# Mix stage written out state by state, with the next sequence's preparation between the states

**Profile.** How to read it: one execution, slowest core, us unless ns; L and a number is a source line. 1 busy time by engine, 2 the same in 40 slices (tenths; PEclk the granted TensorE clock), 3 DMA queues, 4 the chain that set the end, 5 groups by cost and what they waited for, 6 DMA issues and landing times. The chain is left out here.

```text
span 1649.6 us, 16239 instructions
## 1 busy us (share of the span) xinstructions
PE 1254.3 (76%) x4360; PEld 599.0 (36%) x4387; DVE 1364.8 (83%) x1541; ACT 944.9 (57%) x1523; POOL 1219.4 (74%) x709
## 2 busy tenths in 40 slices
PE   3577787768788687786646689888987988898564
PEld 1232333324243332333225534353434434343323
DVE  2388888888898888889968689969997997899766
ACT  3566675765758566674624555564556555555474
POOL 5579788796987969789948369747883976697331
PEclk9699999898998989999986799999999989998877
DMA  4311010120102011020024100000000000000001
GB/s 66 108 52 51 1 77 26 54 68 0 78 33 78 26 52 52 0 78 26 0 93 164 33 1 0 1 1 0 0 0 0 0 0 0 1 0 0 9 1 38
DMA packets 26307, 52.40 MB, mean 32 GB/s; under 512 B 14392, under 2 KB 20288, under 8 KB 21376
## 3 DMA queue, kind: packets, MB, share of 16 engines
q1 hardware_dynamic: 25472, 50.12, 8.8%
q0 software_dynamic: 768, 1.57, 0.6%
HBM read 49.85 MB, written 1.84 MB: 31 GB/s over the span
## 5 line engine op out<-in xcount | busy, mean ns | idle before, releaser
L618 ACT ACTIVATE ps<-delta,A_tok 128x512 f32<-128x512 f32 x384 | 257.4, 685 | 139.0 <-DVE decay L929 87.9
L414 POOL TENSOR_TENSOR dbu<-xdt,arena 128x1536 f32<-128x1536 f32 x86 | 303.7, 3532 | 0.1
L482 POOL TENSOR_TENSOR dbu<-xdt,delta 128x512 f32<-128x512 f32 x192 | 243.8, 1284 | 41.7 <-ACT delta L779 38.5
L1354 PE MATMUL ps<-arena,ident 128*128 128x512 f32 x512 | 266.6, 646 | 10.0 <-DVE arena L934 10.0
L771 ACT ACTIVATE ps<-delta,A_mix 128x512 f32<-128x512 f32 x192 | 131.9, 687 | 196.9 <-DVE hs L1137 175.9
L1137 DVE TENSOR_TENSOR_SCAN hs<-ps,dbu 128x512 f32<-128x512 f32 x192 | 220.9, 1206 | 16.2 <-issue 16.2
L1477 PE MATMUL ps<-xdt,arena 128*128 128x512 f16 (+1 forms) x412 | 162.2, 394 | 55.1 <-DVE h L1126 25.2
L489 POOL TENSOR_TENSOR zs<-zs,decay 128x1024 f32<-128x1024 f32 x64 | 150.7, 2354 | 24.7 <-DVE decay L1142 14.9
L929 DVE TENSOR_TENSOR_SCAN hs<-ps,dbu 128x512 f32<-128x512 f32 x129 | 148.6, 1203 | 19.1 <-ACT ps L618 12.0
L1478 PE MATMUL ps<-xdt,arena 128*128 128x512 f16 (+1 forms) x412 | 161.6, 392 | 0.0
L1479 PE MATMUL ps<-xdt,arena 128*128 128x512 f16 (+1 forms) x412 | 161.4, 392 | 0.0
(11 more groups left out here) (239 smaller groups left out, 2422.0 us busy)
## 6 DMA issues: line engine op xcount, KB each, us to landing
arena<-b_scratch SPq DMA_DIRECT2D x32, 1024.0 KB, 4.7
xdt<-in_L_attn_W_in SPq DMA_DIRECT2D x3, 1536.0 KB, 7.0
decay<-in_L_attn_W_in SPq DMA_DIRECT2D x3, 1536.0 KB, 6.4
out<-h SPq DMA_DIRECT2D x4, 384.0 KB, 2.6
arena<-in_L_tok_in_proj_w SPq DMA_DIRECT2D x2, 576.0 KB, 6.1
zs<-in_L_ffn_w_in SPq DMA_DIRECT2D x1, 768.0 KB, 9.3
arena<-in_L_tok_out_proj_w SPq DMA_DIRECT2D x2, 288.0 KB, 4.2
decay<-in_L_attn_W_in SPq DMA_DIRECT2D x1, 576.0 KB, 4.2
```

The lines of the kernel that those rows point to most:

```text
L414: g.tensor_tensor(dbu_slot(i), xdt_t, row.to_broadcast([P, NC, T]), ALU.mult).then_inc(s("dbu_done"), 1)
L482: g.tensor_tensor(dbu[:, n % 2, c, :], xdt_m[:, c, :], b_m[:, c, :], ALU.mult).then_inc(s("m_dbu_done"), 1)
L618: A(bank(decay_bank(n, c)), delta2[:, it % 2, c, :], ACT.Exp, scale=A_tok[:, it // SEQS, c, n:n + 1]).then_inc(s("decay_ready"), 1)
L1354: last = mm(bank(c), ident[:, :], prod[:, n % 2, c, :], start=False, stop=n == NS - 1)
```

**Timings so far.**

- time, median of 3: 1652.44 us
- the profiled execution: 1651.36 us, span 1649.6 us
- TensorE busy: 1254.3 us (76%)
- VectorE busy: 1364.8 us (83%)
- ScalarE busy: 944.9 us (57%)
- GpSimd busy: 1219.4 us (74%)
- mean granted TensorE clock: 0.898 of full speed

**Computes.**

```python
p = jnp.einsum('bld,od->blo', xn, W_in)          # xn: layer norm of the tokens
z = p[..., :D]
u = p[..., D:2 * D]
dth = p[..., 2 * D:2 * D + R]
Bpar = p[..., 2 * D + R:2 * D + R + D * N].reshape(B, L, D, N)
Cpar = p[..., 2 * D + R + D * N:].reshape(B, L, D, N)
u = (causal_conv(u, conv_w) + conv_b)            # 4 taps
dt = jnp.clip(softplus(einsum('blr,dr->bld', dth, W_dt) + dt_bias), DT_MIN, DT_MAX)
dA = jnp.exp(dt[..., None] * A)
dBu = (dt * u)[..., None] * Bpar
def step(h, inp):
    dA_t, dBu_t, C_t = inp
    h = dA_t * h + dBu_t
    return (h, (C_t * h).sum(-1))
y = scan(step) + u * Dskip
g = y * jax.nn.silu(z)
g = g * jax.lax.rsqrt((g * g).mean(-1, keepdims=True) + 1e-06) * norm_w + einsum('bld,md->blm', x, W_res)
return jnp.einsum('bld,md->blm', g, W_out)
```

**Change tried.** The loop over sequences is written out: a running state number u counts 0 to 63 through all four sequences. While the states of sequence b run, its own z projection, the finish of sequence b-1 and the preparation of sequence b+1 are issued between the states, at fixed states n, on every engine. They share one PSUM bank (MB, bank 2), one after the other; the B projections use two banks (0 and 1) in place of three. On VectorE `middle` stands between a state's scans and its product with C, `after` behind the products. The taps of the convolution go from GpSimd (third chunk) and VectorE to VectorE alone, reading PSUM, with the first tap on ScalarE. The softplus is done in pieces by chunk: parts on ScalarE, VectorE and GpSimd. The statistics of the layer norm are taken once for all 16 token tiles ahead of the Mix weights, and ScalarE applies them. The skip term goes to ScalarE; reciprocals of square roots become exponentials of logarithms. VectorE's drains inside a state give way to waits on semaphores. The core of the diff (the functions not shown are the bodies of the calls, one operation or one chunk each):

```diff
+            def softplus_rest(nx, n):
+
+                if n in (9, 10, 11):
+                    softplus_lost(nx, n - 9)
+                if n in (11, 12, 13):
+                    softplus_total(nx, n - 11)
+
+            def delta_u_product(nx):
+                if nx >= 1:
+                    pool.wait_ge(s("m_dbu_done"), NC * NS * nx)
                 for c in range(NC):
...
+                    pool.wait_ge(s("m_delta_ready"), NC * nx + c + 1)
+                    last = g.tensor_tensor(xdt_m[:, c, :], delta_m[:, nx % 2, c, :], y_m[:, nx % 2, c, :], ALU.mult)
+                last.then_inc(s("m_xdt_ready"), 1)
+                pool.wait_ge(s("m_xdt_ready"), nx + 1)
+
+            for n in range(9, 14):
+                softplus_rest(0, n)
+            delta_u_product(0)
+            for c in range(NC):
+                dbu_product(0, c)
+            for u in range(UNITS):
+                b, n = divmod(u, NS)
+                if n == NS - 1 and b + 1 < SEQS:
+                    delta_u_product(b + 1)
+                if u + 1 < UNITS:
+                    for c in range(NC):
+                        dbu_product(u + 1, c)
+                if b + 1 < SEQS:
+                    softplus_rest(b + 1, n)
+                add_head(u)
+            pool.drain()
...
+            def first_tap(nx, c, bk):
+                act.wait_ge(s("m_u_done"), NC * nx + c + 1)
+                A(y_m[:, nx % 2, c, :], bank(bk), ACT.Identity, scale=cw_mix[:, c, K - 1:K], bias=cb_mix[:, c:c + 1]).then_inc(s("m_u_copied"), 1)
+
+            def softplus_in(nx, c, bk):
+                act.wait_ge(s("m_dtp_done"), NC * nx + c + 1)
+                A(m_e[:, c, :], bank(bk), ACT.Abs, bias=dtb_mix[:, c:c + 1])
+                A(delta_m[:, nx % 2, c, :], bank(bk), ACT.Relu, bias=dtb_mix[:, c:c + 1]).then_inc(s("m_dtp_copied"), 1)
...
+            def square(e):
+                act.wait_ge(s("m_gated"), e + 1)
+                A(zs_m, y_m[:, e % 2], ACT.Square).then_inc(s("m_squared"), 1)
+
...
+            def early(b, n):
+                nx = b + 1 if b + 1 < SEQS else None
+                if n == 0 and nx:
+                    copy_x(nx, 0, MB)
+                if n == 1 and nx:
+                    x_high(nx)
+                if n == 2 and b >= 1:
+                    inverse_rms(b - 1)
+                if n == 5 and nx:
+                    softplus_in(nx, 2, MB)
+                if n in (6, 7, 8) and nx:
+                    first_tap(nx, n - 6, MB)
+                if n == 10 and nx:
+                    normal_tokens(nx)
+                if n == 11 and nx:
+                    copy_hln(nx, 0, MB)
+                if n in (13, 14) and b + 2 < SEQS:
+                    spread_tokens(b + 2, (2 * n - 26, 2 * n - 25))
+
+            def late(b, n):
+                nx = b + 1 if b + 1 < SEQS else None
+                if n == 0 and nx:
+                    copy_x(nx, 1, MB)
+                if n == 1 and b >= 1:
+                    square(b - 1)
+                if n == 2 and nx:
+                    copy_dth(nx, MB)
+                if n in (3, 4) and nx:
+                    softplus_in(nx, n - 3, MB)
+                if n == 5 and nx:
+                    softplus_exp()
+                if n in (6, 7, 8):
+                    copy_z(b, n - 6)
+                if n == 6 and nx:
+                    softplus_one_plus()
+                if n == 7 and nx:
+                    softplus_log(nx, (0, 1))
+                if n == 8 and nx:
+                    softplus_log(nx, (2,))
+                if n == 9:
+                    silu_z()
+                if n == 11 and nx:
+                    copy_hln(nx, 1, MB)
...
+            for u in range(UNITS):
+                b, n = divmod(u, NS)
+                if n == 0:
+                    skip_term(b)
+                more = u + 1 < UNITS
+                if more:
+                    copy_b(u + 1, 0)
+                decays(u, 2)
+                if more:
+                    copy_b(u + 1, 1)
+                    decays(u + 1, 0)
+                early(b, n)
+                if more:
+                    copy_b(u + 1, 2)
+                    decays(u + 1, 1)
+                late(b, n)
+            square(SEQS - 1)
+            inverse_rms(SEQS - 1)
...
+            def taps_mix(nx, c, bk):
+                dve.wait_ge(s("m_u_copied"), NC * nx + c + 1)
+                y = y_m[:, nx % 2, c, :]
+                for k in range(K - 2, -1, -1):
+                    late = K - 1 - k
+                    last = v.scalar_tensor_tensor(y[:, late:], bank(bk, n=T - late), cw_mix[:, c, k:k + 1], y[:, late:], ALU.mult, ALU.add)
+                    if k > 0:
+                        dve.drain()
+                last.then_inc(s("m_taps_done"), 1)
+
+            def softplus_part(nx, cs):
+                for c in cs:
+                    dve.wait_ge(s("m_logs"), NC * nx + c + 1)
+                    v.scalar_tensor_tensor(m_l[c], m_u[:, c, :], 1.0, m_l[c], ALU.subtract, ALU.subtract).then_inc(s("m_part"), 1)
+
...
+            def gate(e):
+                dve.wait_ge(s("m_zs_ready"), e + 1)
+                dve.wait_ge(s("m_head_added"), NS * (e + 1))
+                dve.wait_ge(s("m_tail_used"), NS * (e + 1))
+                y = y_m[:, e % 2]
+                v.tensor_tensor(y, y, zs_m, ALU.mult).then_inc(s("m_gated"), 1)
...
+            def scan(u, c):
+                i = NC * u + c
+                dve.wait_ge(s("m_decay_ready"), i + 1)
+                dve.wait_ge(s("m_dbu_done"), i + 1)
+                if u >= 1 and c != 1:
+                    dve.wait_ge(s("m_head_used" if c == 0 else "m_tail_ready"), u)
+                v.tensor_tensor_scan(hs[:, c, :], m_decay_bank(i), dbu[:, u % 2, c, :], 0.0, ALU.mult, ALU.add).then_inc(s("m_scan_done"), 1)
+
...
+            def middle(b, n):
+                nx = b + 1 if b + 1 < SEQS else None
+                if n in (3, 4) and b >= 1:
+                    add_out(b - 1, n - 3)
+                if n in (6, 7, 8) and nx:
+                    taps_mix(nx, n - 6, MB)
+                if n in (8, 9) and nx:
+                    softplus_part(nx, ((0, 1), (2,))[n - 8])
+                if n in (12, 13) and nx:
+                    add_residual(nx, n - 12, MB)
+
+            def after(b, n):
+                nx = b + 1 if b + 1 < SEQS else None
+                if n == 0 and b >= 1:
+                    gate(b - 1)
+                if n == 1 and nx:
+                    x_low(nx)
+                if n == 5 and b >= 1:
+                    ffn_stats(b - 1)
+                if n == 14 and nx:
+                    clip_delta(nx)
+
...
+            for u in range(UNITS):
+                b, n = divmod(u, NS)
+                scan(u, 0)
+                if u >= 1:
+                    add_tail(u - 1)
                 for c in range(1, NC):
...
+                    scan(u, c)
+                middle(b, n)
+                head_product(u)
+                tail_product(u)
+                after(b, n)
+            add_tail(UNITS - 1)
+            gate(SEQS - 1)
...
+            def b_rows(u, c):
+                i = NC * u + c
+                if i >= 2:
+                    pe.wait_ge(s("m_b_copied"), i - 1)
+                if u % NS == 0 and c == 0:
+                    pe.wait_ge(s("m_low"), u // NS + 1)
+                wide(m_b_bank(i), b_tile(u % NS, c), u // NS).then_inc(s("m_b_done"), 1)
+
+            def c_rows(u, c):
+                if u >= 1 and c == 0:
+                    pe.wait_ge(s("m_head_used"), u)
+                if u >= 1 and c == NC - 1:
+                    pe.wait_ge(s("m_tail_used"), u)
+                wide(m_c_bank(c), c_tile(u % NS, c), u // NS).then_inc(s("m_c_done"), 1)
+
+            def between(b, n):
+
+                nx = b + 1 if b + 1 < SEQS else None
+                if n == 0 and nx:
+                    pe.wait_ge(s("m_res_added"), 2 * nx)
+                    turn_x(nx, 0, MB)
+                if n == 2 and b >= 1:
+                    if nx:
+                        pe.wait_ge(s("m_x_copied"), 2 * nx + 2)
+                    else:
+                        pe.wait_ge(s("m_res_added"), 2 * SEQS)
+                    mean_square(b - 1)
+                if n == 3 and b >= 1:
+                    if nx:
+                        pe.wait_ge(s("m_dth_copied"), nx + 1)
+                    else:
+                        pe.wait_ge(s("m_mean_read"), b)
+                    out_half_mix(b - 1, 0)
+                if n == 4 and b >= 1:
+                    if nx:
+                        pe.wait_ge(s("m_dtp_copied"), NC * nx + 1)
+                    else:
+                        pe.wait_ge(s("m_h_added"), 2 * b - 1)
+                    out_half_mix(b - 1, 1)
+                if n == 5 and nx:
+                    pe.wait_ge(s("m_dtp_copied"), NC * nx + 2)
+                    delta_proj_mix(nx, 2, MB)
+                if n in (6, 7, 8) and nx:
+                    if n == 6:
```

(70 more changed lines are left out.)

537 lines of the change are left out of this document (265 added, 272 removed).

**Outcome.** The edit saved 0.66% of the run time.

| | before | after |
|---|---|---|
| time, median of 4 runs each, same chip | 1652.56 us (1652.36 to 1653.33) | 1641.37 us (1641.23 to 1643.82) |
| ratio, 95% interval | | 0.9934 [0.9919, 0.9949] |
| span of the profiled execution | 1649.6 us | 1642.0 us |
| from the first Mix scan to the gate of the last sequence | 563.81 us | 538.75 us |
| mean granted TensorE clock | 0.898 | 0.89 |

What follows compares the result with a forecast made beforehand. TensorE was taken to bound the states before; with the border work moved in, the largest engine of each state was summed: 520 us from first to last state against 566, the rest equal, giving 1,607 us, range 1,585 to 1,635.

Steps and rivals of the forecast that it cites:

- The prediction's rival: Mix states 2 to 13: waits for the shared bank halve TensorE's clock, about 117 us, near 1,720 us; slower had chance 0.06.
- The sum of the largest engine in each state: Mix: each state takes its largest engine's time, 520 us from first to last state, against 566 before.
- The taps' states: States 6 to 8 of a Mix sequence, with the convolution's taps on VectorE: about 10 to 12 us each.
- the product's states: States 3 and 4 of a Mix sequence, set by TensorE: about 9.3 us each.
- the later ones: States 9 to 15 of a Mix sequence, set by GpSimd: about 7.7 us each.
- Prologue and last finish I leave equal: Ahead of the first Mix state and in the last sequence's finish: times unchanged by the change.

**Why the prediction was wrong.**

The change made the kernel faster, by 11.2 us (1641.37 us against 1652.56, ratio 0.9934 [0.9919, 0.9949]), where a gain of 45 and 1,607 us were forecast. The forecast added up, state by state, the time of the engine that has most to do there, and left what stands ahead of the first state and behind the last as it was. The direction and the mechanism were right; three terms of the sum were not.

**The main cause: the clip of delta, three instructions on VectorE in state 14, took 7.54 us, where one of them takes some 0.42 with GpSimd idle.** It was counted as nothing of its own in a state for which 7.7 us were forecast; that state took 13.84. The clip has one input and its output in SBUF, and in that form it is held while GpSimd works: the first of the three took 5.81 us, through four GpSimd instructions in a row. Three runs show it. As one instruction of all 1,536 elements it took 6.31 us in state 14, and 0.95 ahead of the first sequence; it ended 0.82 us behind the last of four GpSimd instructions in a row. With a pause put into GpSimd's work and nothing else changed, the first clip ended 0.28 us into the pause, the two behind it took 0.41 us each in it, and all three together took 4.18; the kernel took 1630.91 us (ratio 0.9861 [0.9839, 0.9882]). With the upper limit read from a PSUM bank in place of a constant they took 1.87 us beside a GpSimd that was as busy, and the kernel took 1623.05 us (0.9814 [0.9797, 0.983]): this one edit is worth 19.8 us over the three sequences that are prepared, give or take some 4, and the trace shows 17.0 of them between the first scan and the last gate. The trace of the kernel before had the sign: its three clips took 0.43, 1.33 and 1.33 us, the longer two beside a product of GpSimd.

The Trainium skill has a rule that bears on this (SBUF — State Buffer, section Who interferes with whom): VectorE's fast forms with one SBUF input need a port pair that is shared with GpSimd and held for a whole instruction, and a form with at most one SBUF input outside these does not contend. The trace agrees that the form decides (1.87 us against 7.54). By the same section of the Trainium skill the waiting engine is blocked until the other's instruction is over. The third clip of state 14 fits that: it took 1.48 us and ended 0.29 us behind the one product of GpSimd that it met, with the next product already begun. The first does not: 5.81 us (6.31 as one instruction) spanned four of GpSimd's instructions. Why the one got in and the other did not, no run shows.

**What the stop cost beyond itself.** Of the 6.4 us that a middle sequence gained by the new form of the clip (143.45 to 137.09), 2.5 lie in states 14 and 15, where GpSimd's products take back most of what VectorE saves, and 3.9 in the first states of the sequence behind them. While VectorE stood, TensorE too came to a stop, of 4.55 us; then the granted clock was 0.56 on average, the matmuls stood 0.43 us apart, and state 0 of the next sequence took 9.66 us, with VectorE waiting for projections; with the clip read against PSUM the clock was 1.00 there and the state took 7.45. How much of this is the clock and how much the matmuls that the stop left to be done, the runs do not part. State 1 took 9.87 and then 8.13 us, because its two subtractions of low halves, each with two inputs in SBUF, met other instructions of GpSimd (4.35 us together, then 2.62). The prediction's rival, a wait that brings TensorE to half its clock, is in this in small: but TensorE waited for a bank that VectorE had yet to use, and not for the shared one, and it cost one or two states a sequence, not the six that were priced. The clock fell a second time in state 2, around the 24 one-column matmuls of the mean square; that state took 8.7 to 8.8 us with either form of the clip.

**The sum of the largest engine in each state was right where that stop is absent, in part by luck.** Forecast were 131, 137 and 137 us for three sequences and 520 us in all from the first state to the last. Measured were 133.2, 143.5 and 143.7, and 538.75 in all, from the first scan to the last gate. With the clip's form alone changed it was 130.7, 137.1 and 137.1, and 521.7 in all. The taps' states (8.4, 10.1 and 11.3 us, forecast 10 to 12), the product's states (9.7 and 9.6, forecast 9.3) and the later ones (6.6 to 8.9, forecast 7.7 on average) came near their forecasts, since their engines were sized by instructions whose times hardly changed. But with the clip's form changed states 0, 1, 2 and 5 took 34.8 us together, where 6.5 to 8 each make 26 to 32 (state 5 alone took 10.5, with 45 matmuls in place of 30), and the three taps' states took 29.7, where 10 to 12 each make 30 to 36: the two errors went against each other, and the total came out at the 137 us forecast (the ranges alone add up to 128 to 140).

**"Prologue and last finish I leave equal" was wrong by 14 us.** From the Mamba blocks' end to the first scan it took 8.6 us more (137.93, before 129.29). Statistics of all 16 token tiles, taken ahead of the weights, took 5.4 us of VectorE in a stretch where it is waited for: put behind the weights, that stage was back at 76.06 us (79.91 with them ahead, 76.03 before), and the kernel took 1637.06. In ScalarE's program two copies of feed-forward weights and a table load came ahead of the first tokens, 4.1 us; with the order changed and the load dropped, 3.0 us came back in the trace, and the kernel took 1638.18. Some 1.7 us of the 8.6 are not accounted for. From the last gate to the feed-forward block it took 5.35 us more (21.3, before 15.97; 20.0 to 20.4 in seven other traces, which wait about 1 us less for a load), because the output product stood behind the mean square and both halves shared one bank even where nothing else runs. With two banks and the product first it was 15.68 us, and the kernel took 1634.72.

**The account.** The forecast had 45.4 us less than before; in spans 7.6 came (1649.6 to 1642.0). Some 38 us lie between them: 19 in the Mix (538.75 against 520), 8.6 ahead of it, 5.4 at its end (with that load), 2 from a Mix of before that was 563.8 us and not 566, 2.5 in the Mamba blocks, whose code is the same and whose end moves by up to 3.6 us from one execution to another, and 0.9 in the rest. The four edits together (the clip's form, the statistics, the order ahead of the first scan, the last finish) took 1610.9 us, ratio 0.9739 [0.9722, 0.9756], close to the 1,607 forecast.

**What did not hold, and what is left.** The low halves (the two subtractions of state 1 that make the low fp16 part of the next sequence's tokens: 1.52 and 2.83 us where 0.68 is their undisturbed time) looked like a further cause. Moved to GpSimd, they let state 1 fall by 4.2 us and state 2 rise by 4.2, since TensorE then came to its mean square too early. With the mean square moved as well the kernel took 1630.08 us while the clip still stopped VectorE. On top of the four edits the two moves left the time as it was (1611.3 against 1610.9), but not because they did nothing. From the first scan to the last gate it took 4.1 us less (517.7 against 521.8; equal code in this stretch repeats within 0.3 us); 2.1 us more went ahead of the first scan, where the same edit had GpSimd make the first sequence's low halves too, and 1.2 at the last finish. The low halves alone cost 4.3 us on top of the four edits, 2.2 of them ahead of the first scan. So these states seem to hold some 4 us more, which no run has taken by itself. Once the clip is cheap, GpSimd holds the border: with its products of delta and u and of the first state in alternation, state 15 fell from 8.9 to 6.4 us and state 0 rose from 7.45 to 10.15, and the kernel took 1614.91.

**Open.** Whether the granted clock ahead of the first scan (0.65 over 48.8 us in the kernel after, 0.85 over as long before) explains the 1.7 us that are left there was not tried.

**What to carry to other kernels.**

Work that is moved from an idle stretch into a full one has to be priced with its neighbours: a VectorE instruction's time beside an idle GpSimd (0.42 us for a clip) says little of its time beside a busy one (5.81 for the first of three, 7.54 for all), and the profile books the difference as busy time of the instruction, not as a wait. Look, in the kernel before too, for rows of the same line and shape whose times differ several fold (0.43 and 1.33 us there), and give such an instruction an input from PSUM, or GpSimd a pause, before anything is reordered. When a pipeline is written out, what comes ahead of its first pass and behind its last is still in the open: 14 us of this change's gain went there, and two banks and two moved lines brought most of it back.

**What the runs showed of the hardware.**

- An SBUF-to-SBUF instruction of VectorE with one input was held through four GpSimd instructions in a row, until GpSimd paused: 6.31 us, where 0.95 is its time alone. Another of the same form, begun 0.11 us behind the start of a GpSimd product, got in behind that one: 1.48 us, where 0.41 is its time alone.
- With one of two inputs in PSUM the same clip took 0.68 us each time beside a GpSimd busy 10.62 of 10.70 us.
- Instructions with two SBUF inputs got in between GpSimd's, at a price: the low halves took 1.52 and 2.83 us (0.68 undisturbed).
- A wait that was added to GpSimd made the kernel 12.1 us faster.
- A stop of TensorE of 4.55 us was followed by matmuls 0.43 us apart in place of 0.217, that is, at the lower level of 1.2 GHz; the mean granted clock was 0.56 over the 5.6 us behind the clip, and it was back at 1.00 some 8 us behind the clip's end.
